# First eight tiles transposed on TensorE, spin weights in halves, two energy blocks earlier, and FFN weight loads issued earlier, in an eight-core attention and FFN kernel

## What was changed

The first eight tiles of x are transposed on TensorE against an identity matrix that GpSimd builds, and ScalarE copies each from PSUM into xnT; their normalization is taken tile by tile, even tiles applied on VectorE and odd ones on ScalarE, with the square root on ScalarE. The spin weights come as columns 0 to 511, then 512 to 1023, and the weights wj right behind them. Phase A is stepped in half blocks of four PSUM banks, with ("e", 0) and ("e", 1) right behind ("s", 1); the loads of x from the ninth tile on wait for the second quarter of wj. The two early loads of xr move behind the global weights. The first FFN weights are issued before the last steps of GpSimd's attention loop; the values of the last row tile use banks 2 and 3 instead of 6 and 7. In the last output tile the statistics start per half, and scaling, addition and store are split in two.

```diff
-PHASE_A = [("s", 0), ("s", 1), ("s", 2), ("s", 3), ("e", 0), ("s", 4),
-           ("e", 1), ("s", 5), ("e", 2), ("s", 6), ("s", 7), ("e", 3)]
+PHASE_A = ([("s", 0, 0), ("s", 1, 0), ("s", 0, 1), ("s", 1, 1)]
+           + [(kind, b, h) for kind, b in
+              [("e", 0), ("e", 1), ("s", 2), ("s", 3), ("s", 4), ("e", 2),
+               ("s", 5), ("s", 6), ("s", 7), ("e", 3)] for h in range(2)])
+DONE = {(kind, b): 4 * pos + 4 for pos, (kind, b, h) in enumerate(PHASE_A)
+        if h == 1}
+N_GRP = 4 * len(PHASE_A)
+NPT = 8
...
+        def pv_bank(t):
+            return 6 if t < NQ - 1 else 2
...
-            for k in range(8):
-                xn_transpose(k)
-            for j in range(KC):
-                sp.wait_ge(d_w[j], 16)
-            for k in range(8, 8 + XAHEAD):
+            sp.wait_ge(d_wj[1], 16)
+            for k in range(NPT, NPT + XAHEAD):
                 x_load(k)
-            for k in range(8, NT):
+            for k in range(NPT, NT):
                 xn_transpose(k)
                 if k + XAHEAD < NT:
...
+            for nb in range(2):
+                sp.wait_ge(a_out, NQ + nb)
+                sp.dma_start(out=out_t[NQ - 1][:, nb * 512:(nb + 1) * 512],
+                             in_=ob[:, 3, nb * 512:(nb + 1) * 512]
+                             ).then_inc(d_out[3], 16)
...
-            gp.wait_ge(d_x[4], 16)
+            gp.memset(ident[:], 1.0).then_inc(l_id, 1)
+            gp.wait_ge(l_id, 1)
+            gp.affine_select(out=ident[:], in_=ident[:], pattern=[[-1, P]],
+                             compare_op=ALU.is_equal, fill=0.0, base=0,
+                             channel_multiplier=1).then_inc(l_id, 1)
+            gp.wait_ge(d_x[5], 16)
             for j in range(KC):
-                gp.dma_start(out=wspT[:, j, :], in_=wsp_c[j]
-                             ).then_inc(d_w[j], 16)
-            gp.wait_ge(d_x[3], 32)
+                gp.dma_start(out=wspT[:, j, 0:512], in_=wsp_r[:, j, 0:512]
+                             ).then_inc(d_wa[j], 16)
+            for i in range(4):
+                gp.dma_start(out=wspT[:, 2 * i:2 * i + 2, 512:1024],
+                             in_=wsp_r[:, 2 * i:2 * i + 2, 512:1024]
+                             ).then_inc(d_wb[i], 16)
             for i in range(4):
                 gp.dma_start(out=wjT[:, 2 * i:2 * i + 2, :],
                              in_=wj_r[:, 2 * i:2 * i + 2, :]
-                             ).then_inc(d_wj, 16)
-            for t in range(2):
-                gp.dma_start(out=xr[:, t, :], in_=x_t[t]).then_inc(d_xr[t], 16)
-            gp.wait_ge(p_grp, GRP0[("s", 7)] + 8)
+                             ).then_inc(d_wj[i], 16)
+            gp.wait_ge(p_grp, DONE[("s", 7)])
...
+                if t == NQ:
+                    gp.wait_ge(p_qk, 4 * NQ)
+                    for hb in range(3):
+                        gp.dma_start(out=wgu[:, hb, 0], in_=wg_d[hb]
+                                     ).then_inc(d_gu[hb], 16)
+                        gp.dma_start(out=wgu[:, hb, 1], in_=wu_d[hb]
+                                     ).then_inc(d_gu[hb], 16)
                 if t - 1 < NQ:
...
         def pe_prog(pe):
+            def tile_transposes(k):
+                if k % 2 == 0:
+                    pe.wait_ge(v_xn, k // 2 + 1)
+                else:
+                    pe.wait_ge(a_xn, k // 2 + 1)
+                for j in range(KC):
+                    tr = pe.transpose(tbank(k)[:, j * P:(j + 1) * P],
+                                      xn[:, k, j * P:(j + 1) * P], ident[:])
+                tr.then_inc(p_tr, 1)
+
+            pe.wait_ge(l_id, 2)
+            for k in range(4):
+                tile_transposes(k)
+            for pos, (kind, b, h) in enumerate(PHASE_A):
+                w = wspT if kind == "s" else wjT
+                b0 = 4 * (pos % 2)
+
+                def moving(i):
+                    if kind == "s":
+                        return xnT[:, b % 2, i, :]
+                    return s_FM[:, i, b * 512:(b + 1) * 512]
+
+                if kind == "s" and b < 2:
+                    pe.wait_ge(a_xnT, 4 * b + 4)
+                elif kind == "s":
...
+                    pe.wait_ge(a_ev, DONE[("s", b)])
+                if (kind, b, h) in (("s", 0, 0), ("s", 0, 1), ("e", 0, 0)):
+
+                    if pos >= 2:
+                        pe.wait_ge(a_ev, 4 * (pos - 1))
+                    for i in range(KC):
+                        if kind == "s" and h == 0:
+                            pe.wait_ge(d_wa[i], 16)
+                        elif kind == "s":
+                            pe.wait_ge(d_wb[i // 2], 16)
+                        else:
+                            pe.wait_ge(d_wj[i // 2], 16)
+                        for c in range(4):
+                            o = (4 * h + c) * P
+                            mm = pe.matmul(bank(b0 + c), w[:, i, o:o + P],
+                                           moving(i), start=(i == 0),
+                                           stop=(i == KC - 1))
+                            if i == KC - 1:
+                                mm.then_inc(p_grp, 1)
+                        if pos == 0 and i < 4:
+                            tile_transposes(4 + i)
+                    continue
+                for c in range(4):
+                    o = (4 * h + c) * P
+                    if pos >= 2:
+                        pe.wait_ge(a_ev, 4 * (pos - 2) + c + 1)
+                    for i in range(KC):
+                        mm = pe.matmul(bank(b0 + c), w[:, i, o:o + P],
+                                       moving(i), start=(i == 0),
+                                       stop=(i == KC - 1))
+                    mm.then_inc(p_grp, 1)
...
+                    elif q == 0 and t < NQ - 1:
+                        pe.wait_ge(v_z, t)
                     elif q == 0:
-                        pe.wait_ge(v_z, t)
+                        pe.wait_ge(v_sev, 4 * NQ)
                     pe.wait_ge(d_pT[q], 16 * (t + 1))
                     for nb in range(2):
                         for m in range(8 * q, 8 * q + 8):
-                            mm = pe.matmul(bank(6 + nb), pT[:, m, :],
+                            mm = pe.matmul(bank(pv_bank(t) + nb), pT[:, m, :],
...
-                if n < 4:
+                if n < 2:
                     pe.wait_ge(v_sev, 4 * NQ)
+                elif n < 4:
+                    pe.wait_ge(v_z, NQ)
...
+            def xnT_copy(k):
+                s.wait_ge(p_tr, k + 1)
+                s.copy(out=xnT[:, k // 4, :, (k % 4) * P:(k % 4 + 1) * P],
+                       in_=tbank(k).rearrange("p (j f) -> p j f", f=P)
+                       ).then_inc(a_xnT, 1)
+
+            for k in range(NPT):
+                s.wait_ge(v_var0, k + 1)
+                s.activation(out=sd0[:, k:k + 1], in_=mv0[:, 2 * k + 1:2 * k + 2],
+                             func=AF.Sqrt, bias=eps_col[:]).then_inc(a_sd0, 1)
+                if k % 2 == 1:
+                    s.wait_ge(v_rb0, k // 2 + 1)
+                    s.activation(out=xn[:, k, :], in_=xs[:, k, :],
+                                 func=AF.Identity, bias=nb0[:, k:k + 1],
+                                 scale=ri0[:, k:k + 1]).then_inc(a_xn, 1)
+                if k >= 1:
+                    xnT_copy(k - 1)
+            xnT_copy(NPT - 1)
...
+            def apply0(k):
+                v.wait_ge(a_sd0, k + 1)
+                mark(v.reciprocal(out=ri0[:, k:k + 1], in_=sd0[:, k:k + 1]))
+                settle()
+                if k % 2 == 0:
+                    v.tensor_scalar(out=xn[:, k, :], in0=xs[:, k, :],
+                                    scalar1=mv0[:, 2 * k:2 * k + 1],
+                                    scalar2=ri0[:, k:k + 1],
+                                    op0=ALU.subtract, op1=ALU.mult
+                                    ).then_inc(v_xn, 1)
+                else:
+                    v.scalar_tensor_tensor(out=nb0[:, k:k + 1],
+                                           in0=mv0[:, 2 * k:2 * k + 1],
+                                           scalar=-1.0, in1=ri0[:, k:k + 1],
+                                           op0=ALU.mult, op1=ALU.mult
+                                           ).then_inc(v_rb0, 1)
+
+            for k in range(NPT):
+                o = 12 * (k % 4)
+                v.wait_ge(d_x[k], 16)
+                v.bn_stats(out=st6[:, o:o + 6], in_=xs[:, k, 0:512])
+                mark(v.bn_stats(out=st6[:, o + 6:o + 12],
+                                in_=xs[:, k, 512:1024]))
+                settle()
+                v.bn_aggr(out=mv0[:, 2 * k:2 * k + 2],
+                          in_=st6[:, o:o + 12]).then_inc(v_var0, 1)
+                apply0(k)
+            v.wait_ge(v_var0, NPT)
...
+                parts = [(0, 1024)] if t < NQ - 1 else [(0, 512), (512, 1024)]
+                for f0, f1 in parts:
+                    v.scalar_tensor_tensor(out=ob[:, slot, f0:f1],
```

(145 more changed lines are left out.)

22 lines of the change are left out of this document (4 added, 18 removed).

## The program it belongs to

```python
x  # [4, 4096, 1024]
def attn(x):
    s = einsum('bni,oi->bno', x, W_spin) + b_spin
    glob = einsum('bmd,od->bmo', mean(s, axis=1), W_global)
    e = einsum('bnd,od->bno', s, W_J)
    a = softmax(einsum('bnd,bmd->bnm', e, s) / 32, axis=-1)
    return tanh(beta * (s + glob + einsum('bnm,bmd->bnd', a, s)))
def ffn(x):                      # weights are int32, scaled by 1/127
    return (silu(x @ wg.T) * (x @ wu.T)) @ wd.T
x = x + layernorm(attn(layernorm(x)))
x = x + layernorm(ffn(layernorm(x)))
```

## Baseline

| what | value |
|---|---|
| time, median of 3 runs (lowest, highest) | 1181.99 us (1180.89, 1182.48) |
| profiled execution: its own time, its span on the slowest core | 1181.98 us, 1180.4 us |
| spans of the 8 cores | 1172.4 to 1180.4 us |
| busy: PE, DVE, ACT, POOL | 1115.3, 450.8, 244.2, 93.8 us |
| share of PE in the chain that ended last | 91% |
| 0 to 60 us: PE busy, DMA share | 23.04 us, 0.95 |
| 60 to 110 us: PE busy, DMA share | 36.16 us, 1.00 |
| 110 to 400 us: PE busy, DMA share | 290.00 us, 0.53 |
| last record of matmuls: start and duration | 1159.65 us, 11.60 us |

### Profiler output for the unedited kernel

How to read it: one execution, slowest core, us unless ns; L and a number is a source line. 1 busy time by engine, 2 the same in 40 slices (tenths; PEclk the granted TensorE clock), 3 DMA queues, 4 the chain that set the end, 5 groups by cost and what they waited for, 6 DMA issues and landing times.

```text
span 1180.4 us, 14980 instructions; the slowest of 8 cores (1172.4 to 1180.4 us)
## 1 busy us (share of the span) xinstructions
PE 1115.3 (94%) x5136; PEld 503.7 (43%) x5136; DVE 450.8 (38%) x1156; ACT 244.2 (21%) x435; POOL 93.8 (8%) x124
## 2 busy tenths in 40 slices
PE   0759999999999999999999899999999999999996
PEld 0324444444444444444444344444444444444443
DVE  6446420125555555555555532121221212232323
ACT  0224334131211111112222111111111111111111
POOL 2100000101111111111111200000100000000000
PEclk9979999999999999999999999999999999999998
DMA  9998639933433334444444623544442220322321
GB/s 212 200 224 195 156 75 183 146 63 81 90 81 81 81 81 81 81 98 81 82 89 91 124 63 54 82 80 72 72 81 45 36 36 1 115 99 107 107 90 54
DMA packets 179435, 114.25 MB, mean 97 GB/s; under 512 B 154784, under 2 KB 154784, under 8 KB 179360
## 3 DMA queue, kind: packets, MB, share of 16 engines
q1 hardware_dynamic: 160128, 67.13, 26.4%
q0 software_dynamic: 18080, 41.95, 18.5%
q10 hardware_dynamic: 1152, 4.19, 1.1%
HBM read 83.89 MB, written 16.78 MB: 85 GB/s over the span
## 4 chain that ended last, share of the span: by engine, by line
PE 91%; SPq 3%; DMA 3%; DVE 2%; issue 1%; ACT 0%; DVEq 0%; POOL 0%; ACTq 0%; POOLq 0%
PE ps L390 19%; PE ps L407 18%; PE ps L435 14%; PE ps L445 14%; PE ps L467 14%; PE ps L359 7%; PE ps L372 5%; SPq L199 3%; DMA xs<-x 1%; DMA wgu<-wu 1%; DMA xnT<-xn 0%; PE ps L418 0%; DVE st L582 0%; DVE st L584 0%; SPq L205 0%
## 5 line engine op out<-in xcount | busy, mean ns | idle before, releaser
L407 PE MATMUL ps<-s_tok,pT 128*128 128x512 bf16 x1024 | 223.6, 379 | 1.7 <-DVE sg L646 1.7
L390 PE MATMUL ps<-s_FM,eT 128*128 128x512 bf16 x1024 | 223.6, 379 | 0.0
L435 PE MATMUL ps<-xn2T,wgu 128*128 128x512 bf16 x768 | 183.0, 381 | 3.4 <-DMA wgu<-wu 3.4
L445 PE MATMUL ps<-xn2T,wgu 128*128 128x512 bf16 x768 | 181.5, 379 | 0.0
L467 PE MATMUL ps<-wdT_sb,h_act 128*128 128x512 bf16 x768 | 165.9, 379 | 0.0
L694 DVE SCALAR_TENSOR_TENSOR h_act<-silu_b,ps 128x512 bf16<-128x512 f32 x96 | 66.0, 688 | 256.9 <-PE ps L445 256.9
L407 PEld LDWEIGHTS ps<-s_tok,pT 128*128 128x128 bf16 x1024 | 100.0, 98 | 122.9 <-issue 2.2
L390 PEld LDWEIGHTS ps<-s_FM,eT 128*128 128x128 bf16 x1024 | 100.3, 98 | 120.7
L505 ACT ACTIVATE S_sb<-S_sb,nmx 128x1024 bf16<-128x1024 f32 x64 | 72.7, 1136 | 232.6 <-DVE nmx L628 232.6
L435 PEld LDWEIGHTS ps<-xn2T,wgu 128*128 128x128 bf16 x768 | 75.4, 98 | 95.2 <-issue 5.5
L445 PEld LDWEIGHTS ps<-xn2T,wgu 128*128 128x128 bf16 x768 | 75.2, 98 | 91.0 <-issue 0.7
(11 more groups left out here) (62 smaller groups left out, 480.6 us busy)
## 6 DMA issues: line engine op xcount, KB each, us to landing
xs<-x SPq DMA_DIRECT2D x24, 512.0 KB, 5.6
xr<-x POOLq DMA_DIRECT2D x16, 512.0 KB, 5.5
x_sc<-xr POOLq DMA_DIRECT2D x16, 512.0 KB, 3.0
x1b<-x_sc SPq DMA_DIRECT2D x16, 512.0 KB, 4.1
out<-ob SPq DMA_DIRECT2D x16, 512.0 KB, 3.9
wgu<-wg POOLq DMA_DIRECT2D x24, 256.0 KB, 4.5
wgu<-wu POOLq DMA_DIRECT2D x24, 256.0 KB, 5.2
wdT_sb<-wdT POOLq DMA_DIRECT2D x6, 1024.0 KB, 10.5
```

Source lines behind the costliest of these rows:

```text
L390: mm = pe.matmul(bank(2 * slot + half), eT[:, j, t * P:(t + 1) * P], s_FM[:, j, m0:m0 + 512], start=(j == 0), stop=(j == KC - 1))
L407: mm = pe.matmul(bank(6 + nb), pT[:, m, :], s_tok[:, m, nb * 512:(nb + 1) * 512], start=(m == 0), stop=(m == NT - 1))
L435: mm = pe.matmul(bank(n % 4), wgu[:, hb % 3, 0, j, :], xn2T[:, j, tb * 512:(tb + 1) * 512], start=(j == 0), stop=(j == KC - 1))
L445: mm = pe.matmul(bank(4 + n % 4), wgu[:, hb % 3, 1, j, :], xn2T[:, j, tb * 512:(tb + 1) * 512], start=(j == 0), stop=(j == KC - 1))
```

## Expected

TensorE was taken to bound the kernel, its idle time being what can be won. Start 30, less 2, plus 5 at the FFN and 2 at the tail made 35 us, so 1147 us, range 1139 to 1160.

## Timing with the edit

The kernel now needs 1.5% less time.

| what | value |
|---|---|
| time of the changed kernel, its two undisturbed runs | 1164.29 and 1163.51 us |
| ratio to the kernel before (95% interval) | 0.9847 (0.9823 to 0.987) |
| kernel before in the same comparison, median of 4 | 1182.24 us |
| profiled execution: its own time, its span on the slowest core | 1164.29 us, 1162.7 us |
| spans of the 8 cores | 1156.0 to 1162.7 us |

The change makes the kernel faster by 1.5%, some 18 us; 35 us were forecast, and 1164 us lies above the forecast range. Two more timed runs of it, in which one die ran at a lower clock, are left out, and so are such runs in every comparison here.

What follows compares the result with a forecast made beforehand.

Steps and rivals of the forecast that it cites:

- The first half block "near 31 us": Start: the first half block, containing the transposes of tiles 4 to 7, was estimated to end near 31 us.
- 28 us net at the start: Start: four blocks done near 80 us instead of 110.82, about 30 us won, less 2 us taken off.
- normalized tiles reach TensorE about as they land: Start: with the eight DMA transposes gone, normalized x tiles get to TensorE about when their loads land; no separate size.
- the 2 us taken off for xnT: Spin blocks s2, s3, s4: they follow each other while xnT holds two, s4's transposes having one block of time; 2 us deducted.
- 5 us at the step into the FFN: Step into the FFN: both waits and the first gate group's half speed go, up to 6.9 us, 5 counted.
- the lack of slack that the prediction did name: FFN: the last xn2 chain has less slack, so 5 us are counted of up to 6.9.
- 2 us at the tail: Tail, 9 us long: halves and a shorter chain save an estimated 2 us.
- The strongest way to the other side: x from the ninth tile queues behind spin and wj, TensorE runs dry, gain given back: 1186 us; chance of slower 0.03.

## Afterwards

### Why the prediction was right in direction and wrong in size

The main cause of the measured gain is that TensorE idles less at the start, as forecast. Its waits for the first transposed tiles and for those of the third block, 36.2 and 13.8 us, become 21.5 and 0.4 us, and it reaches the first scores 23.65 us earlier (197.51 instead of 221.16). That is more than the whole gain of 17.7 us in the profiled spans; the tail adds 2.0, and 7.3 and 0.7 us are lost in between. How much of the start belongs to the transposes on TensorE, to the tile-by-tile normalization, to the weights in halves or to the earlier energy blocks is not shown: no run took one of them out alone. The traces only bear on it. Before the change the eight DMA transposes were issued from 17.89 us on, for 21.42 us, and the first block began at 36.18; after it the fourth tile was transposed on TensorE at 19.98. And the DMA transposes of the third block's tiles were issued from 58.10 us on, so that TensorE, which began the energy blocks at 58.79, would have found none of them finished.

The direction was right; the size was not. The forecast of 35 us was 28 at the start (30, less 2 because xnT holds only two blocks), 5 at the step into the FFN and 2 at the tail. Measured were 23.65 at the start, a loss of 7.3 between the first scores and the first values for which the sum had no term, a loss of 0.7 at the step into the FFN, and 2.0 at the tail.

**The first half block "near 31 us", so 28 us net at the start.** It ended at 38.07 (35.1 to 38.1 on the eight cores), and the start gave 23.65. The step that failed is "normalized tiles reach TensorE about as they land". VectorE waits for a square root that ScalarE takes behind the apply and the copy of earlier tiles, and each pair of tiles costs 6.0 us or more. With statistics and square root taken one tile ahead a pair cost 4.45 us, the second half block started at 31.92 instead of 38.07 us, and the kernel took 1158.2 us instead of 1163.9. The start lost 4.35 us of its forecast and not the whole 7, because the 2 us taken off for xnT were hardly needed (0.4 us of waits) and the forecast had rounded some 1.5 us down.

**No term between the start and the FFN.** The sum carried the start's gain unchanged to the end. What failed is that it followed only the loads that feed the spin blocks, and not the next users of the same DMA queue. SP issues the 32 transposes of s_tok, the spins as the values need them, which take 62.62 us here and took 61.28 before, behind the last transposes of xnT, and those wait for spin block 5. With energy blocks 0, 1 and 2 all ahead of it, block 5 is the ninth block instead of the eighth, so these transposes began 8.5 us earlier, while TensorE came 23.65 us earlier; it waited 5.4 us in the second tile's scores and then took 5.36 us for 16 matmuls that take 3.45 at full speed, with a mean granted clock of 0.64 from 230 to 236 us: 7.3 us in all. With energy block 2 moved behind spin block 5 alone, the wait was gone on all cores and the kernel took 1157.6 us. With the two xr loads taken out of the transposes' way alone, the wait fell from between 2.4 and 5.4 to between 0.5 and 2.3 us on the eight cores, and the kernel took 1158.0 us.

**5 us at the step into the FFN.** The mechanism was right: the wait for the first FFN weights (3.4 us), the one for VectorE ahead of the last tile's values (1.7) and the half speed of the first gate group went. But the prediction asked only what the earlier loads release, not what they collide with. Issued at 631 us, they land on the DMA transposes of the last row tile's exponentials (pT), whose issue grows from 4.67 to 13.77 us; TensorE waits 4.76 us and then runs half a block in 9.75 instead of 6.9 us. The step costs 0.7 us more than before. With the same loads held until those transposes had landed, the wait was gone on all cores and the kernel took 1158.1 us; then a wait of 2.8 us for the last transposes of the FFN's input (xn2) came out, the lack of slack that the prediction did name, and 4.7 of the 7.8 us won were lost to it and to the slow matmuls behind it.

**2 us at the tail.** Right: 7.2 instead of 9.1 us from the last matmul to the end.

The strongest way to the other side, with TensorE dry behind the energy blocks, did not happen: the wait ahead of all later spin blocks together is 0.4 us on the slowest core and at most 0.8 on any.

What stays open is whether these repairs add up, and how much each is worth in time: each was run alone, all came out within 1 us of each other, some 6 us below the changed kernel, and for two of them the traces show only some 3 us that are the edit's.

### What to carry to other kernels

When the bounding engine is brought forward, follow each queue that feeds it in program order to the end: a gain of 23.65 us at the start lost 7.3 us at the first place where the queue had not moved as far. A load that is moved up should be placed by what is on the DMA engines at that moment, not only by when its buffer is free; here 8 us later was better. And where two engines hand a scalar back and forth for each tile, look whether one tile of distance between statistics and use shortens the pace; here it took 6.0 us a pair of tiles to 4.45.

### What the runs showed of the hardware

The DMA transposes of this kernel fill the DMA engines. A stretch of the kernel after in which they are nearly alone, windows view (start and end, length, busy of each engine, granted clock, DMA share, GB/s):

```profile
160.00:180.00 20.00, 19.95 (x93) 9.07 (x93) 0.00 (x0) 9.14 (x24) 0.00 (x0) 1.00 1.06 179
```

Each transpose of s_tok moves 128 x 1024 values of two bytes (0.26 MB) and is issued some 1.37 us after the one before, which makes 191 GB/s; the row has 179 over its 20 us, with a DMA share of 1.06. The Trainium skill, in Advanced Engine Details and Errata, section "X-Bar Transpose (TRN2)", expects 350 to 400 GB/s of such transposes; in this case the measured rate, on eight cores at once, is about half of it, and the measurement decides. On TensorE the eight transposes of a tile, of the same size, take 1.01 us for the first tiles and 0.61 us for the sixth and seventh.
